# A new order of work in the fill of an adaLN kernel: the first two batches' row weights, projections and weight splits

**Trace summary.** The page is one execution under the profiler, slowest core; times in us unless marked ns, Lnnn a source line. Parts: engine busy times, 40 slices in busy tenths (PEclk is TensorE's granted clock), DMA queues, the critical chain, the costliest instruction groups (busy, mean ns, idle before and its releaser), DMA issues.

```text
span 644.6 us, 14257 instructions
## 1 busy us (share of the span) xinstructions
PE 637.5 (99%) x5117; PEld 619.2 (96%) x5117; DVE 515.4 (80%) x940; ACT 297.4 (46%) x687; POOL 305.7 (47%) x264
## 2 busy tenths in 40 slices
PE   8899999999999999999999999999999999999998
PEld 5799999999999999999999999999999999999997
DVE  6898888779787778878879786888878878586465
ACT  6866654353534525354353634435354353533222
POOL 4786854453545444354543535444354543434320
PEclk9999999999999999999999999999999999999999
DMA  8455023242312424132242312424132242213100
GB/s 318 159 152 140 1 63 104 74 125 63 94 47 84 106 74 118 32 101 67 74 122 73 97 38 74 111 73 122 39 100 57 57 106 57 60 32 74 43 22 21
DMA packets 48713, 54.34 MB, mean 84 GB/s; under 512 B 5568, under 2 KB 29952, under 8 KB 48672
## 3 DMA queue, kind: packets, MB, share of 16 engines
q1 hardware_dynamic: 48528, 53.74, 30.0%
q10 hardware_dynamic: 144, 0.13, 0.1%
HBM read 39.34 MB, written 14.52 MB: 84 GB/s over the span
## 4 chain that ended last, share of the span: by engine, by line
PE 95%; DVE 2%; POOL 1%; ACT 1%; issue 1%; POOLq 0%; DVEq 0%; ACTq 0%
PE bank L1517 18%; PE bank L1518 18%; PE bank L1519 18%; PE bank L1542 9%; PE bank L1543 9%; PE bank L1544 9%; PE bank L1620 3%; PE bank L1622 3%; PE bank L1621 3%; POOL a_lo L551 1%; PE bank L1737 1%; PE bank L1742 1%; PE bank L1600 1%; POOL w_lo L346 1%; DVE den L1252 1%
## 5 line engine op out<-in xcount | busy, mean ns | idle before, releaser
L551 POOL TENSOR_TENSOR a_lo<-act,a_hi 128x512 fp32r<-128x512 f32 x123 | 166.4, 1353 | 219.9 <-ACT a_hi L728 218.3
L728 ACT ACTIVATE a_hi<-act 128x512 fp32r<-128x512 f32 x127 | 80.2, 631 | 220.0 <-DVE act L1067 219.9
L1517 PE MATMUL bank<-yT_hi,w_hi 128*128 128x256 f32 x512 | 143.4, 280 | 1.1 <-DVE yT_lo L1215 1.1
L1518 PE MATMUL bank<-h2T_lo,w_hi 128*128 128x256 f32 x512 | 143.4, 280 | 0.0
L1519 PE MATMUL bank<-h2T_hi,w_lo 128*128 128x256 f32 x512 | 143.1, 279 | 0.0
L1517 PE MATMUL bank<-h2T_hi,w_hi 128*128 128x256 f32 x512 | 143.1, 279 | 0.0
L1518 PE MATMUL bank<-yT_lo,w_hi 128*128 128x256 f32 x512 | 142.9, 279 | 0.0
L1519 PE MATMUL bank<-yT_hi,w_lo 128*128 128x256 f32 x512 | 142.8, 279 | 0.0
L1542 PE MATMUL bank<-w_hi,a_hi 128*128 128x256 f32 x496 | 139.4, 281 | 0.3 <-POOL a_lo L551 0.2
L1543 PE MATMUL bank<-w_lo,a_hi 128*128 128x256 f32 x496 | 139.5, 281 | 0.0
L1544 PE MATMUL bank<-w_hi,a_lo 128*128 128x256 f32 x496 | 139.4, 281 | 0.0
(11 more groups left out here) (163 smaller groups left out, 1046.1 us busy)
## 6 DMA issues: line engine op xcount, KB each, us to landing
rows<-mod_rows SPq DMA_DIRECT2D x30, 256.0 KB, 3.8
stage<-weights SPq DMA_DIRECT2D x27, 256.0 KB, 5.0
h_blocks_dram<-stage SPq DMA_DIRECT2D x104, 64.0 KB, 1.8
stage<-h_blocks_dram SPq DMA_DIRECT2D x26, 256.0 KB, 3.2
hx<-x SPq DMA_DIRECT2D x16, 256.0 KB, 4.1
x_again<-x SPq DMA_DIRECT2D x16, 256.0 KB, 3.9
out<-x SPq DMA_DIRECT2D x15, 256.0 KB, 2.1
y_blocks_dram<-stage SPq DMA_DIRECT2D x52, 64.0 KB, 1.8
```

Source lines behind the costliest of these rows:

```text
L551: pool.tensor_tensor(a_lo[:, s, :], act[:, s % NACT, :], a_hi[:, s, :].bitcast(F32), ALU.subtract).then_inc(alo_ready, 1)
L728: se.activation(a_hi[:, s, :], act[:, s % NACT, :], ACT.Copy).then_inc(ahi_ready, 1)
L1517: pe.matmul(out, w_hi[:, c:c + P], hi, start=k == 0, stop=False)
L1518: pe.matmul(out, w_hi[:, c:c + P], lo, start=False, stop=False)
```

**Starting point.**

| | before |
|---|---|
| device time, median of 3 (lowest to highest) | 647.39 us (647.27 to 647.54) |
| profiled execution, device time / span | 646.36 us / 644.6 us |
| PE busy | 637.5 us, 99% |
| DVE busy | 515.4 us, 80% |
| ACT busy | 297.4 us, 46% |
| POOL busy | 305.7 us, 47% |
| granted TensorE clock, mean | 0.999 |

**Computes.**

```python
mod = (_silu(L0_c) @ L0_wmod).reshape(L0_c.shape[0], 6, 1, -1)
sa, ca, ga, sb, cb, gb = (mod[:, k] for k in range(6))
ga = (2 * (ga >= 0) - 1) * jnp.maximum(jnp.abs(ga), 0.25)     # gb likewise
h = _layernorm(x) * (1 + ca) + sa
# mixer
qkv = _rms(h) @ w_qkv.T
q, k, v = jnp.split(qkv, 3, axis=-1)
q, k = _rms(q), _rms(k)
w = jnp.exp(k)
y = sigmoid(q) * (cumsum(w * v, axis=1) / (cumsum(w, axis=1) + 1e-06))
u, g = jnp.split(y @ w_swiglu.T, 2, axis=-1)
x = x + ga * (h + u * silu(g) @ w_out.T)
# feed-forward
h = _layernorm(x) * (1 + cb) + sb
x = x + gb * ((silu(h @ w_gate.T) * (h @ w_up.T)) @ w_down.T)
```

**Change tried.** In the fill alone: the row weights of scale and shift are loaded as two halves on both sides of the load of x, and multiplied by the repeated c of batch 0 only (256 columns a product, not 512). Batch 1's rows come from the product of all batches' rows, copied to VectorE's reach by one product with a 16x128 selection matrix (`second`) into `acc_d`; VectorE reads them there. Batch 0's projections (`Q_first`) are made k first, then v, then q, with tiles interleaved, into other banks, and ScalarE's squares, VectorE's arguments and the exponentials follow that order. The gate's products and the second product for all rows are cut in two and put between other products. The `split` calls, loads and row copies of the fill are put at other places in the lists of ScalarE, VectorE, GpSimd and the load queue; `split(0, 1, 2)` stay VectorE's, the rest GpSimd's. (Three hunks that name semaphores and the bank of a turned tile are cut.)

```diff
@@ -37,7 +37,7 @@
 QUAD = 32
 QUADS = P // QUAD
 LOOP = (0, 3)
-WARMUP = 8
+WARMUP = 7
 GATE_CH = 2 * D // P
 
 
@@ -164,7 +164,8 @@
 
         wrow = x1[:, :, :, :].rearrange("p r t d -> p r (t d)")
         wgate = act[:, :, :]
-        c_rep = junk[:, :, :].rearrange("p k (e m) -> p k e m", e=2)
+        c_rep = junk[:, :, 0:P]
+        second = gb_out[0:NBATCH, P:2 * P]
         gate_rows_sb = gb_out[0:GATE_CH * NBATCH, 0:P]
         rows_sb = [rows_a[0:NBATCH, :],
                    x1[0:NBATCH, 0, :, :].rearrange("p t d -> p (t d)"),
@@ -183,13 +184,18 @@
 
         first_ps = [acc_d, mps[1]]
 
+        rep_ps = [up_ps[0], up_ps[1]]
+        q_ps, rows_ps = acc_o, acc_d
+
         gate_raw = mps[0][:, 0:GATE_CH * NBATCH]
         gate_turned = mps[0][0:GATE_CH * NBATCH, D:D + P]
 
 
         st_loaded = [sem(f"st_loaded{k}") for k in range(NST)]
         c_loaded = sem("c_loaded")
-        wrow_loaded = [sem(f"wrow_loaded{r}") for r in range(2)]
+        wscale_loaded = sem("wscale_loaded")
+        wshift_loaded = sem("wshift_loaded")
+        wrow_loaded = sem("wrow_loaded")
         wgate_loaded = sem("wgate_loaded")
         x_loaded = [sem(f"x_loaded{k}") for k in range(4)]
         xa_loaded = sem("xa_loaded")
...
...
...
@@ -464,8 +472,8 @@
                 for c in cs:
                     load_chunk(c)
 
-            def load_wrow(r):
-                sp.dma_start(wrow, wmod_dram[r]).then_inc(wrow_loaded[r], 16)
+            def load_wrow_half(k, loaded):
+                sp.dma_start(wrow[:, :, half(k)], wmod_dram[0][:, :, half(k)]).then_inc(loaded, 16)
 
             def store_rows(r):
                 if r < 2:
@@ -477,20 +485,20 @@
                                  rows_sb[r]).then_inc(rows_stored[r], 16)
 
             sp.dma_start(c_sb[:, :, :], cT_dram).then_inc(c_loaded, 16)
-            load_wrow(0)
+            load_wrow_half(1, wscale_loaded)
             load_x(at(0))
-            chunks(0, 1, 2, 3, 4)
+            load_wrow_half(0, wshift_loaded)
+            chunks(0, 1, 2)
             load_x(at(1))
-            chunks(5)
+            chunks(3, 4)
             sp.dma_start(wgate, wmod_dram[2]).then_inc(wgate_loaded, 16)
-            chunks(6, 7, 8)
-            sp.wait_ge(h_done, TPB)
+            chunks(5, 6, 7, 8)
+            sp.wait_ge(mod_ps, 1)
+            sp.dma_start(wrow, wmod_dram[1]).then_inc(wrow_loaded, 16)
+            chunks(9, 10)
+            store_rows(0)
             load_x(at(2))
-            chunks(9)
-            sp.wait_ge(mod_ps, 1)
-            load_wrow(1)
-            chunks(10, 11)
-            store_rows(0)
+            chunks(11)
             load_x_again(0)
             chunks(12, 13)
             sp.wait_ge(h_done, TPB * 2)
@@ -638,22 +646,22 @@
             pool.affine_select(out=hx[:, 3, 0, P:2 * P], in_=hx[:, 3, 0, P:2 * P], compare_op=ALU.is_ge, fill=0.0,
                                base=-1, pattern=[[1, P]], channel_multiplier=-1).then_inc(cst_made, 1)
             ln1_scale(0)
-            pool.wait_ge(h_done, TPB)
-            split(3, 4)
+            rms_scale(at(0))
+            qk_scale_first(1, rk_ready)
             ln1_scale(1)
-            rms_scale(at(0))
-            split(5)
-            qk_scale_first(1, rk_ready)
-            split(6)
+            split(3)
+            pool.wait_ge(wwlo_ready, 1)
+            split(4)
             qk_scale_first(0, rqk_ready)
             kv_first()
             rms_scale(at(1))
+            pool.wait_ge(y_ready, 1)
+            split(5, 6)
+            qk_scale(1)
+            split(7)
+            pool.wait_ge(ww_sum, 2)
+            split(8)
             ln1_scale(2)
-            pool.wait_ge(y_ready, 1)
-            split(7)
-            qk_scale(1)
-            split(8)
-            pool.wait_ge(ww_sum, 2)
             split(9, 10)
             low(s_step(0, 0), 0)
             split(11)
@@ -735,11 +743,9 @@
 
             def rep_part(e):
 
-                rows = (rows1, rows2)[e]
-                se.wait_ge(rep_ps, e + 1)
-                se.activation(rows[:, D:2 * D], up_ps[e][:, D:2 * D], ACT.Copy, scale=0.5,
-                              bias=1.0).then_inc(rep_ready, 1)
-                se.activation(rows[:, 0:D], up_ps[e][:, 0:D], ACT.Copy, scale=0.5).then_inc(rep_ready, 1)
+                se.wait_ge(rep_made, e + 1)
+                se.activation(rows1[:, half(1 - e)], rep_ps[e][:, 0:D], ACT.Copy, scale=0.5,
+                              bias=1.0 - e).then_inc(rep_ready, 1)
 
             def h_squares(B, tiles=range(TPB)):
                 b = B[0]
@@ -748,10 +754,9 @@
                     if not isinstance(b, int) or b > 1:
                         se.wait_ge(sq_done, 2 * TPB * b)
                     elif b:
-                        se.wait_ge(hsq_ready, TPB * b)
-                        se.wait_ge(sq_done, TPB * (t + 1))
+                        se.wait_ge(sq_done, 2 * TPB)
                     else:
-                        se.wait_ge(rep_ps, 2)
+                        se.wait_ge(rep_made, 2)
                     se.activation(junk[:, t, :], hx[:, B[4], t, :], ACT.Square,
                                   accum_out=hsq[:, B[2], t:t + 1]).then_inc(hsq_ready, 1)
 
@@ -770,18 +775,29 @@
                 se.activation(tok[:, B[2], t, 2 * D:3 * D], gt_ps[bk][:, 0:D], ACT.Copy,
                               scale=r1[:, B[2], t:t + 1]).then_inc(v_out, 1)
 
+            def squares_first(s):
+
+                for t in range(TPB):
+                    if s:
+                        src = up_ps[t][:, half(1)]
+                        se.wait_ge(k_ps, t + 1)
+                        se.wait_ge(hsq_ready, TPB)
+                    else:
+                        src = q_ps[:, half(t)]
+                        se.wait_ge(qk_ps, TPB)
+                        se.wait_ge(sq_done, TPB)
+                    se.activation(junk[:, t, :], src, ACT.Square,
+                                  accum_out=qk_sq[:, t, s:s + 1]).then_inc(sq_done, 1)
+
             def qk_squares(B, t, bk, order=(0, 1)):
                 b = B[0]
                 se.wait_ge(qk_ps, TPB * b + t + 1)
                 for s in order:
                     if t == 0:
-                        se.wait_ge(hsq_ready, TPB * (b + 1) if later(b) else TPB)
-                        if later(b):
-                            se.wait_ge(sq_done, 2 * TPB * b)
+                        se.wait_ge(hsq_ready, TPB * (b + 1))
+                        se.wait_ge(sq_done, 2 * TPB * b)
                     else:
                         se.wait_ge(sq_done, 2 * TPB * b + s + 1)
-                        if isinstance(b, int) and b == 0 and s == 0:
-                            se.wait_ge(hsq_ready, TPB + 1)
                     se.activation(junk[:, s, :], up_ps[bk][:, s * D:(s + 1) * D], ACT.Square,
                                   accum_out=qk_sq[:, t, s:s + 1]).then_inc(sq_done, 1)
 
@@ -811,13 +827,16 @@
             def tanh_q_first():
                 se.wait_ge(rqk_ready, 1)
                 for t in range(TPB):
-                    se.activation(tok[:, 0, t, 0:D], up_ps[t][:, 0:D], ACT.Tanh,
+                    se.activation(tok[:, 0, t, 0:D], q_ps[:, half(t)], ACT.Tanh,
                                   scale=rqk[:, t, 0:1]).then_inc(qk_out, 1)
 
             def kv_first():
 
                 se.wait_ge(cum_ps, 1)
                 se.activation(y_sb[:, 0, :], first_ps[1][:, 0:D], ACT.Copy).then_inc(kvc_ready, 1)
+
+            def gate_first():
+
                 se.wait_ge(qk_out, TPB)
                 for t in range(TPB):
                     q = tok[:, 0, t, 0:D]
@@ -849,10 +868,11 @@
                 se.wait_ge(gate_ps, 1)
                 se.activation(gate_rows_sb, gate_turned, ACT.Copy).then_inc(gate_out, 1)
 
-            def rows_part(r):
-                se.wait_ge(mod_ps, 2 * r + 1)
-                se.activation(rows_sb[r][:, 0:D], acc_o[0:NBATCH, 0:D], ACT.Copy, scale=0.5).then_inc(row_step, 1)
-                se.activation(rows_sb[r][:, D:2 * D], acc_o[0:NBATCH, D:2 * D], ACT.Copy, scale=0.5,
+            def rows_part():
+
+                se.wait_ge(mod_ps, 3)
+                se.activation(rows_sb[1][:, 0:D], acc_o[0:NBATCH, 0:D], ACT.Copy, scale=0.5).then_inc(row_step, 1)
+                se.activation(rows_sb[1][:, D:2 * D], acc_o[0:NBATCH, D:2 * D], ACT.Copy, scale=0.5,
                               bias=1.0).then_inc(row_step, 1)
 
             def ww_hi_part(B):
@@ -928,39 +948,35 @@
 
             se.wait_ge(c_loaded, 16)
             se.activation(c_th[:, :, :], c_sb[:, :, :], ACT.Tanh, scale=0.5).then_inc(cth_ready, 1)
+            rep_part(0)
             split(0)
-            rep_part(0)
+            rep_part(1)
             split(1, 2)
             hT_hi_part(at(0))
+            h_squares(at(0))
             split(3)
-            rep_part(1)
+            squares_first(1)
             split(4)
-            h_squares(at(0))
-            rows_part(0)
-            split(5)
-            qk_squares(at(0), 0, 0)
```

(196 more changed lines are left out.)

**Effect.** About level: a run takes 0.36% more time than it did.

| | before | after |
|---|---|---|
| device time, median | 647.33 us (646.59 to 647.56, 6 runs) | 649.73 us (649.13 to 650.25, 6 runs) |
| ratio, 95% interval | | 1.0036 (1.0024 to 1.0048) |
| profiled execution, time / span | 646.36 / 644.6 us | 650.25 / 648.5 us |
| mean granted clock there | 0.999 | 0.997 |
| PE busy | 637.5 us | 639.1 us |

The kernel became 2.4 us slower, 0.36%. Executions of both kernels differ among themselves in the mean granted clock: 0.997 in some, 0.999 or 1.000 in the others, and those at 0.997 are 1.0 to 1.7 us longer. Of the changed kernel three executions were at 0.999 or more (median 649.15 us) and three at 0.997 (650.16).

A forecast was written before the change was run, and what follows sets the result against it. TensorE was taken to bound the kernel outside the fill. In the fill 1.9 us gained at S(0, 0), about 1.5 lost again at batch 1 and GpSimd's splits, left 0.4: 647.0 us, range 645.3 to 648.3.

The forecast's parts named there:

- no change likeliest: Whole kernel: a time within 0.2% of the one before, chance 0.50, against 0.34 for faster and 0.16 for slower.
- the end is set by what TensorE gains or loses by about 46 us: Whole kernel: outside the fill TensorE bounds it, so only its queue's gain or loss by about 46 us moves the end.
- x and A(0), batch 0's turn, come 0.8 us earlier: Start of the fill: half the first row products and an earlier x bring A(0) about 0.8 us earlier.
- S(0, 0), the first mixer product, starts at 26.6: TensorE in the fill: the first mixer product starts at about 26.6 instead of 28.51, 1.9 us earlier.
- the gain meets batch 1: Batch 1 in the fill: exponentials at about 29.4, only 0.7 us earlier, T(1) at about 34.2; TensorE idles after S(0, 1).
- a slower case: Batch 1's squares on ScalarE come later behind splits, GpSimd's three splits end at 37.2: 648.4 us; slower had chance 0.16.
- GpSimd's three splits behind the pair sum end at 35.9: GpSimd in the fill: 32.0 plus three times 1.3 gives 35.9, against 36.01; TensorE reaches 46.2 only 0 to 0.6 earlier.

The follow-up runs named there:

- batch 1's path freed: Changed kernel with ScalarE's split(6) ahead of the turned y and VectorE's batch 1 arguments ahead of batch 2's statistics and the gate's rows: 650.09 us, ratio 1.0036.

**Why the prediction was wrong.**

The prediction was 647.0 us, no change likeliest; the time was 649.73 us (647.33 before), over the range. **The main cause: the change moved side tasks, splits of weights above all, out of idle times to behind the first batch's y. On GpSimd they now stand between batch 1's pair sum and the low parts behind it, and on ScalarE and VectorE, for a smaller share, ahead of that sum; this is the chain that ends the fill.** (The pair sum is VectorE's sum of the terms of batch 1's two tiles; its running sums on TensorE, T(1), and GpSimd's next splits wait for it. The low parts are those that batch 0's last products, up to O(0, 3), wait for.) From the pair sum's end to the first low part the changed kernel has 4.98 us, where the kernel before has 3.34. GpSimd was busy for 5.75 us of the first 20, where it had been for 9.79. With the side tasks moved forward again (GpSimd busy for 6.51 us of the first 20), the root put behind the low parts, and TensorE's products and the loads left as the change has them, the kernel took 647.71 us (647.16 before on that chip, ratio 1.0009, interval 0.9999 to 1.0018, against 1.0036 for the change).

How much of the loss this is depends on how the clock is counted. By the medians it is three quarters of it. At a mean clock of 0.999 or more that kernel is 1.1 us over the kernel before (647.71 against 646.57), and the changed kernel by estimate 2.0 to 2.6 over it (its 649.15 against 646.57 to 647.13, the medians of the kernel before in the three sets of experiments). Profiles at full clock say the same: the last waiting product of the fill starts 2.91 us later than before in the changed kernel with its clock kept up, and 1.45 later with the side tasks put back. So about half of the loss is shown to be theirs; the rest is taken up below.

**That the end is set by what TensorE gains or loses by about 46 us: right.** In the profiles the span is the start of the last waiting product of the fill plus 598.4 us: 46.23 and 644.6 before, 50.10 and 648.5 after, 47.68 and 646.1 with the side tasks put back.

**That x and A(0), batch 0's turn, come 0.8 us earlier: wrong.** A(0) started at 9.94, not at about 8.7 (9.48 before). The statistics of x did begin earlier, 5.20 against 5.90. But ScalarE's timeline of the changed kernel shows the copy of the shift rows behind the first split, which waited for its chunk:

```profile
8.01 0.63 ACT L725 ACTIVATE w_hi<-stage 128x512 fp32r<-128x512 f32 x1 [1.11 <-DMA stage<-weights]
8.54 0.37 ACT L747 ACTIVATE rows<-bank 128x256 f32<-128x256 f32 x1
```

Before, the first split had started at 6.49. The product of the shift rows itself ended only at 7.90, so the split costs the copy at most 0.64 us. The loads of the first 10 us moved 210 GB/s instead of 269, and 774 of their packets instead of 284 were under 2 KB: the row weights in halves are read in shorter pieces. That the pieces made it slower is argued from these rows, not tried.

**That S(0, 0), the first mixer product, starts at 26.6, 1.9 us earlier: wrong, 29.83, 1.32 later.** Beside A(0), batch 1's layer norm waits for the rows' product, its turn comes at 18.40 instead of 16.96, and T(0) stands behind that turn. y was ready at 26.25, only 0.66 us earlier than before, and its turn then waited in TensorE's queue for batch 1's projections and half a product for all rows, to 27.50. The clock took part: TensorE ran at 1.2 GHz (granted clock 0.50) from 20 to 23 us, behind a time with idle gaps and products of 16 columns, and T(0) and Q(1) took 6.9 us instead of 5.3. Yet it isn't the main cause: the changed kernel's three executions at a mean clock of 0.999 or more still had 649.15 us. With products put into TensorE's idle times no execution had the lower clock, and the kernel took 649.82 us, against 647.13 for the kernel before at the same clock. By the Trainium skill, "TensorE: Matmul & The Clock Gate", Part 1, the gate judges activity in a window that runs freely, which would let the same program be slowed in some executions and not in others; the runs agree, as each of the two kernels has executions at either mean clock.

**That the gain meets batch 1, whose exponentials come at 29.4 and whose pair sum ends at 32.0: right in kind, far too small.** The exponentials came at 32.20, and the pair sum ended at 34.77 (32.67 before). Most of the lateness is batch 1's turn, 1.44 us later where the forecast needs it earlier, and the lower clock: from that turn to the pair sum the changed kernel took 16.37 us, and 15.40 with its clock kept up, where the kernel before took 15.71. The squares of tile 1 and a split behind the turned y on ScalarE were foreseen; on VectorE the statistics of batch 2 and the gate's rows, moved ahead of batch 1's arguments, were not. With these tasks put back the stretch took 15.04, so they cost 0.36 there. They can cost more: a split, a square and the gate's rows moved in the same way in the kernel before raised it to 649.61 us from 647.84 (2.1 us at equal clock). The prediction had a slower case, squares late behind splits so that GpSimd's three splits end at 37.2: they ended at 39.75.

**That GpSimd's three splits behind the pair sum end at 35.9, as before (36.01), so that the chain behind them is no later: wrong, and this is the step on which the sum rested.** They ended at 39.75, 3.85 us later than forecast. Of that 2.77 is the pair sum's, at 34.77 instead of 32.0, and 1.08 what stands behind it: the prediction counted three splits, 3.9 us, and missed that the reciprocal root for batch 2's layer norm had been moved in between as well, 1.16 us, though the diff shows it. This order alone, put into the kernel before, raised it to 649.38 us from 647.23, 1.1 to 1.4 us of it at equal clock. The 3.87 us between the two profiles, more than the 2.4 between the medians, are: 1.44 from batch 1's later turn, 0.66 from there to its pair sum, 1.64 from the sum to the first low part, and 0.13 behind that. With the clock kept up they are 2.91: 1.48 from the turn, 0.31 less than before from there to the sum, then 1.62 and 0.12; so the 0.66 is the lower clock's.

The first theory after the result, that GpSimd's order was all, fell too. Put back by itself in the changed kernel, it gave 650.44 us: its two splits ran beside batch 1's products and sum on VectorE and stretched them, so T(1) came no earlier. Only when the splits and small tasks were put back on all three engines did the chain get its old length. POOL's and PE's timelines of that kernel (647.71 us):

```profile
34.21 2.99 POOL L354 TENSOR_TENSOR w_lo<-stage,w_hi 128x512 fp32r<-128x512 f32 x2 [1.43 <-DVE tok L1250]
37.46 1.31 POOL L559 TENSOR_TENSOR a_lo<-act,a_hi 128x512 fp32r<-128x512 f32 x1 [0.26 <-ACT a_hi L735]
...
36.20 0.47 PE L1719 MATMUL bank<-ww_hi,tri 128*128 128x512 f32 x1 [0.32 <-DVE ww_lo L1256]
47.68 0.36 PE L1571 MATMUL bank<-w_hi,a_hi 128*128 128x256 f32 x1 [0.20 <-POOL a_lo L559]
```

From T(1) to the last wait are 11.48 us, as in the kernel before (34.75 to 46.23), and the wait is 0.20 us again. From the pair sum's end (34.13) to the first low part are 3.33 us, as before. From the turn of batch 1 to its pair sum are 15.04 us instead of 15.71: 0.67 shorter than before. **What stays open** is the rest, 1.1 us at equal clock. In that profile the last wait is 1.45 us later than before, and that is batch 1's turn, 2.13 later, less the 0.67. Batch 1's turn was at 19.09 there, and at 17.92 to 20.18 in all profiles with the new TensorE list, against 16.96 to 17.53 with the old one. That this later turn is the rest of the loss, nearly half of it at equal clock, is argued, not shown: the halves of the row weights and the copied rows were not tried by themselves.

**What to carry to other kernels.**

Making one chain start earlier by moving side work behind it pays only if that work finds idle time before the next chain needs its engine. So count, for each engine, the tasks between the last input of the critical chain and its output, with every task the diff moved there, small ones too. Undoing one move alone can mislead, since the moved work then meets another engine's operands; put the whole backlog back in one run as well, and see what is left of the loss. And compare executions at equal granted clock where they differ.

**What the runs showed of the hardware.**

**VectorE and GpSimd slow each other on operands in SBUF.** The two products of batch 1 (128x256, both inputs in SBUF) took together 0.75 us with GpSimd idle, 1.30 beside one split and 1.86 beside two; the sum (128x512) took 0.69 alone and 1.65 when it started during a split. The two splits beside them took 2.94 us, where they had 2.56 behind the root in the changed kernel. DVE's timeline of the changed kernel with batch 1's path freed, where no split ran beside them:

```profile
34.08 0.75 DVE L1247 TENSOR_TENSOR tok<-tok 128x256 f32<-128x256 f32 x2
34.86 0.69 DVE L1251 TENSOR_TENSOR tok<-tok 128x512 f32<-128x512 f32 x1
```

By the Trainium skill, "GPSIMD Engine Reference", section 1, GpSimd shares its SBUF interfaces with VectorE and contends with its instructions that have two SBUF inputs. The traces agree: beside one split the two products took 0.55 us longer, and the sum 0.96.

**One program runs at two mean clocks.** Of 17 executions of the kernel before on one chip, 11 had 0.999 or 1.000 with a median of 647.13 us, and 6 had 0.997 with 648.34. An edit can move the share between the two, and by it the median: on that chip none of six executions was at 0.997 with products put into the changed kernel's idle times, and all six were when GpSimd's order was put back as well.

**A wait of 3 us was followed by a halved clock, twice.** In the changed kernel with GpSimd's order put back, TensorE was idle for 3.05 us ahead of T(1) at 36.87, and the granted clock was 0.50 from 38 to 40 us, while TensorE was busy throughout. With products in its idle times as well, the wait was 3.07 us, T(1) started at 38.04, and the clock was 0.50 from 38 to 41. Not every slow stretch has such a wait ahead of it: that of the changed kernel from 20 to 23 us came behind idle times of at most 0.51 us each.
